# Graph network layers: relational sums of untransformed rows in a sliding buffer, relation matrices applied per group

## The chip, the cores and the metric

The program runs on one NeuronCore of a Trainium2 chip. The metric is device time in microseconds (us). Five engines work in parallel and meet at semaphores: PE (TensorE, matmuls), VectorE (DVE), ScalarE (ACT), GpSimd (POOL) and SyncE (SP, which here only issues DMAs). All arrays are in HBM; a tile in the core's memory has 128 partitions.

## The reference, cut to what matters

A graph of 12500 nodes with 212500 directed edges (100000 drawn, their reverses, and a loop at each node), sorted by destination, goes through four pre-normalised residual layers of width 128. The first is two relational convolutions with 10 relations:

```python
def _rgcn_layer(x, src, dst, edge_type, w_rel, root, bias):
    seg = dst * NUM_REL + edge_type
    sums = segment_sum(x[src], seg, num_segments=N * NUM_REL)
    cnt = segment_sum(ones, seg, num_segments=N * NUM_REL)
    mean = (sums / maximum(cnt, 1.0)[:, None]).reshape(N, NUM_REL, -1)
    return einsum('nrd,rdo->no', mean, w_rel) + x @ root + bias

edge_type = argmax(msg[:, 16:26], axis=1)
h = relu(_rgcn_layer(x, src, dst, edge_type, w_rel1, root1, b1))
return _rgcn_layer(h, src, dst, edge_type, w_rel2, root2, b2)
```

Then come a layer with 3 relations and an edge weight, two mean aggregations (which need each node's degree) with a batch norm, and a filter layer. The last three layers' computation is the same before and after.

## The kernel before

**Edges.** The edges are padded to 104 groups (`ngroups`) of 16 tiles of 128 edges; four tiles are a quad. Since edges are sorted, a quad's destinations fit a window of 128 nodes. Nodes come in 25 blocks of 512 (`nsb`).

**A gather pass.** For each of the passes 1 to 5, GpSimd issues 16 indirect DMAs a group (L988), each fetching 128 rows of 512 bytes from a table in HBM into one of two row banks. VectorE makes a 128x128 one-hot matrix per tile (edge by window position, times the edge's weight), PE multiplies rows by one-hots and sums the four tiles of a quad in one PSUM bank (L1511), and VectorE adds the window to `acc`, the transposed sums of all nodes (L2077). ScalarE stages indices and weights for each group (L1127 to L1135). GpSimd's gathers of group g wait for ScalarE's `row_staged` and for PE's products of group g - 2. Pass 6 is the filter layer; GpSimd there writes with indirect DMAs that add (L974).

**The relational layers.** Before pass 1 a counting stage runs (`count_pass`, `counting`): one-hots in bf16 and 11-row products count the edges of each relation and node. The inverse counts go through HBM and come back as three bf16 parts (`inv3`). Between the groups of that stage the first dense layer runs (`early_norm`, `early_transposes`, `early_products`): norm, relu, and the product of each node's row with all 10 relation matrices, 1280 columns a node, stored as a table with 10 rows a node (L935). An edge's table row is `10 * src + type`. In pass 1 (`LOOKUP`) ScalarE makes relation one-hots from types that SP loads (L1096, L1099), PE looks the weights 1/count up with them (L1529), and VectorE folds the weight into the one-hot (L2091) and keeps it in `wt_a` for pass 2, which also looks up the inverse degrees (L1540).

**Between passes.** Behind pass 1, the table of the second relational layer is made for all 25 blocks (`superblocks`, 12 chunks a block, L1769). Layers 2, 3 and 4 are in `FLOWS`: their dense work for a block is done inside the pass before, some groups behind the sums (`flow_step`), and only the last two blocks are left for the time after the pass (`flow_tail`).

**Setup.** SP loads the edge features in 13 chunks and VectorE takes the argmax of each (L1812 to L1815); then VectorE tests whether the edges fit the windows (L1827 to L1842). If they don't, all passes are repeated over shifted windows (`reps`).

## Time and profile before

| | us |
|---|---|
| median of 3 runs (15258.97 to 15273.86) | 15272.33 |
| span of the profiled execution | 15276.8 |
| first gather of pass 1 | 783.86 |
| pass 1, first to last gather | 2088.7 |
| from there to the first gather of pass 2 | 300.5 |
| pass 2 | 2089.6 |
| from there to the first gather of pass 3 | 117.3 |
| from the first gather of pass 3 to the end | 9896.9 |

The profile is of one execution; its own time is the span, 0.03% above the median. A row of a timeline gives start, duration, engine, line and operation, out<-in, count, and in brackets the idle time before it with what ended that. A row of a list of groups gives line, engine and operation, shapes and count, then busy us and mean ns of one, then the idle time before. A row of the windows table gives busy time and count of each engine, then the mean of the granted TensorE clock, the DMA share and GB/s.

### The profile page before, as it was taken

The page shows a single profiled execution, that of the slowest core. Times are in us where ns is not written, and L with a number is a line of the kernel's source. Part 1 is how long each engine was busy: PE and PEld are TensorE (multiplying, and loading weights), DVE is VectorE, ACT ScalarE, POOL GpSimd, SP SyncE. Part 2 cuts the span into 40 slices and gives each one's busy share as a digit, 9 for nine tenths or more (in the row PEclk, how much of TensorE's full clock was granted, in tenths as well). Part 3 has the DMA queues.
Part 4 walks back from the last instruction along what each step waited for, and adds up shares of the span by engine and source line. Part 5 has one row for each costly group of instructions (what it writes and reads, how often), then busy time and mean ns, then how long its engine had stood idle before and what let it go on. Part 6 is the DMA issues. An engine that isn't in the chain of part 4 may idle for free.

```text
span 15276.8 us, 182468 instructions
## 1 busy us (share of the span) xinstructions
PE 8330.7 (55%) x36304; PEld 6595.7 (43%) x36305; DVE 6774.9 (44%) x28198; ACT 3280.0 (21%) x7306; POOL 10729.2 (70%) x10213
## 2 busy tenths in 40 slices
PE   5744444654545434444444444343444888888877
PEld 3434444434444334444333333333333666666655
DVE  8622222255555433333333333455555544444443
ACT  3433333310000000000000000000000555555553
POOL 0077777457777567777677777777776888888882
PEclk8855555765555555555555555555555777777777
DMA  2334333432222332222222222333333677776775
GB/s 101 130 109 104 104 104 104 151 105 70 69 68 69 92 93 62 62 62 62 55 55 55 56 56 55 94 104 103 102 103 86 126 124 124 124 125 124 124 120 128
DMA packets 1136166, 1438.31 MB, mean 94 GB/s; under 512 B 215293, under 2 KB 752532, under 8 KB 1135932
## 3 DMA queue, kind: packets, MB, share of 16 engines
q0 software_dynamic: 535072, 786.82, 24.3%
q1 hardware_dynamic: 547156, 619.34, 14.0%
q10 hardware_dynamic: 53748, 30.36, 0.7%
q14 instruction: 162, 1.33, 0.0%
q8 instruction: 28, 0.46, 0.0%
HBM read 1101.27 MB, written 334.40 MB: 94 GB/s over the span
## 4 chain that ended last, share of the span: by engine, by line
POOL 54%; issue 23%; DMA 12%; PE 4%; DVE 4%; ACT 1%; POOLq 1%; ACTq 1%; DVEq 0%; SPq 0%
POOL scratch L988 25%; POOL rows L988 24%; DMA agg_dram<-scratch,sum_row 11%; POOL agg_dram L974 5%; DVE rows L1989 2%; PE ps L1769 1%; DVE scratch L1975 1%; ACTq L1110 0%; DMA table_dram<-tab_s 0%; PE ps L1511 0%; DMA rows<-table_dram,row_st 0%; PE ps L1718 0%; PE ps L1717 0%; POOLq L472 0%; PE ps L1743 0%
## 5 line engine op out<-in xcount | busy, mean ns | idle before, releaser
L988 POOL DMA_INDIRECT rows<-table_dram,row_st x4160 | 3971.7, 955 | 1487.3 <-issue 1264.9
L988 POOL DMA_INDIRECT scratch<-table_dram,row_st x4160 | 3976.3, 956 | 1267.6 <-issue 1260.6
L1511 PE MATMUL ps<-scratch 128*128 128x128 f32 x8320 | 2062.0, 427 | 2924.4 <-DMA scratch<-table_dram,row_st 2827.1
L1511 PE MATMUL ps<-tab_s,rows 128*128 128x128 f32 x8320 | 2053.9, 425 | 2932.4 <-DMA rows<-table_dram,row_st 2843.6
L1511 PEld LDWEIGHTS ps<-tab_s,rows 128*128 128x128 f32 x8320 | 1779.4, 316 | 3254.2 <-issue 1803.0
L1511 PEld LDWEIGHTS ps<-scratch 128*128 128x128 f32 x8320 | 1790.9, 318 | 3217.4 <-issue 2386.6
L2077 DVE TENSOR_TENSOR acc<-ps,acc 128x128 f32 x2080 | 608.1, 292 | 5566.5 <-PE ps L1511 5350.0
L974 POOL DMA_INDIRECT agg_dram<-scratch,sum_row x1664 | 2653.0, 1594 | 533.3 <-issue 383.8
L1127 ACT ACTIVATE row_st<-row_i 128x16 int32 (+1 forms) x520 | 110.2, 212 | 5116.8 <-PE ps L1511 5013.5
L2121 DVE TENSOR_SCALAR tab_s<-ps,rw_st 128x128 f32<-128x128 f32 x3328 | 1094.9, 406 | 145.5 <-ACT rw_st L1135 87.2
L2121 DVE TENSOR_SCALAR scratch<-ps,rw_st 128x128 f32<-128x128 f32 x3328 | 1094.6, 406 | 111.1 <-ACT rw_st L1135 71.7
L1404 PE MATMUL ps<-scratch,tab_s 128*128 128x128 f32 x3328 | 647.2, 357 | 342.3 <-DVE scratch L2243 341.4
L2091 DVE SCALAR_TENSOR_TENSOR scratch<-iota,rw_st,ps 128x128 f32<-128x128 f32 x2496 | 709.1, 346 | 222.6 <-ACT rw_st L1135 84.4
L1404 PEld LDWEIGHTS ps<-scratch,tab_s 128*128 128x128 f32 x3328 | 582.3, 263 | 388.6 <-issue 387.9
L1556 PE MATMUL ps<-scratch,wfilt 20*128 20x512 f32 x836 | 586.8, 788 | 151.7 <-DMA scratch<-in_feat 149.1
L1601 PE MATMUL ps<-scratch,rows 128*128 128x128 f32 x3328 | 597.9, 338 | 81.3 <-DVE rows L2221 69.5
L1601 PEld LDWEIGHTS ps<-scratch,rows 128*128 128x128 f32 x3328 | 549.2, 250 | 109.0 <-DVE rows L2221 60.9
L2237 DVE COPY sum_row<-etype 128x4 int32 (+1 forms) x416 | 84.8, 204 | 1150.8 <-POOLq L973 1144.7
L1564 PEld LDWEIGHTS ps<-wfilt,scratch 128*128 128x128 f32 x3336 | 584.3, 247 | 20.9
L1564 PE MATMUL ps<-wfilt,scratch 128*128 128x128 f32 x3336 | 582.5, 333 | 0.0
L935 POOL DMA_DIRECT2D table_dram<-tab_s x100 | 53.9, 539 | 688.5 <-ACT tab_s L1185 688.5
L2243 DVE SCALAR_TENSOR_TENSOR scratch<-ps,rw_st,rows 128x128 f32<-128x128 f32 x1664 | 468.6, 345 | 71.3 <-ACT rows L1363 58.6
(253 smaller groups left out, 10848.2 us busy)
## 6 DMA issues: line engine op xcount, KB each, us to landing
scratch<-in_src_row SPq DMA_DIRECT2D x832, 256.0 KB, 3.5
table_dram<-tab_s POOLq DMA_DIRECT2D x200, 640.0 KB, 3.2
scratch<-type_dram SPq DMA_DIRECT2D x416, 256.0 KB, 3.4
scratch<-in_dst_row SPq DMA_DIRECT2D x416, 256.0 KB
rows<-table_dram,row_st POOLq DMA_INDIRECT x4160, 2.5
scratch<-table_dram,row_st POOLq DMA_INDIRECT x4160, 2.5
scratch<-table_dram SPq DMA_DIRECT2D x416, 64.0 KB
agg_dram<-scratch,sum_row POOLq DMA_INDIRECT x1664
```

The source lines that it names most:

```text
L974: pool.indirect_dma_start(agg_dram[j], bass.IndirectOffsetOnAxis(ap=sum_row[:, QUAD * q + j:QUAD * q + j + 1], axis=0), sums[:, q, j * P:( ...
L988: pool.indirect_dma_start(row_banks[bank][:, u, :], None, table_dram[k], bass.IndirectOffsetOnAxis(ap=row_st[:, bank, u:u + 1], axis=0)).t ...
L1404: mm = pe.matmul(ps[q % 2][:, j * P:(j + 1) * P], same[:, u, :], msg[:, u, :], start=True, stop=True)
L1511: mm = pe.matmul(ps[bank][:, q * P:(q + 1) * P], rows[:, u, :], hot[:, u, :], start=u % QUAD == 0, stop=u % QUAD == QUAD - 1)
L1556: pe.matmul(ps[4][:], wfilt1[:], feat[:, q, :], start=True, stop=True).then_inc(f1_mm, 1)
L1564: mm = pe.matmul(ps[6 + b][:, j * P:(j + 1) * P], f_buf[:, 2, b, j * P:(j + 1) * P], W["wfilt2"][:], start=False, stop=j == QUAD - 1)
L1601: mm = pe.matmul(ps[5][:, j * P:(j + 1) * P], hotT[:, q % 2, j * P:(j + 1) * P], nodes[:, q % 2, :], start=True, stop=True)
L1989: i = dve.tensor_scalar(hot_b[:, bank, v, :], iota_b[:], rw_c[:, u % STAGES, 0, v:v + 1], None, ALU.is_equal)
L2077: dve.tensor_tensor(window, ps[bank][:, q * P:(q + 1) * P], window, ALU.add).then_inc(add_done, 1)
L2091: i = dve.scalar_tensor_tensor(out=out(u), in0=iota[:], scalar=rw[:, 0, u:u + 1], in1=looked_up(j), op0=ALU.is_equal, op1=ALU.mult, accum_ ...
L2121: one_hots(q, lambda u: dve.tensor_scalar(hot[:, u, :], ps[7][:, 0:P], rw[:, 0, u:u + 1], rw[:, 1, u:u + 1], ALU.is_equal, ALU.mult))
L2243: i = dve.scalar_tensor_tensor(out=msg[:, u, :], in0=ps[6 + q % 2][:, j * P:(j + 1) * P], scalar=rw_st[:, 1, u:u + 1], in1=picked[:, q % 2 ...
```

## The change

Passes 1 and 2 (now `UNITS`) gather the untransformed rows, one table row a node, with `src` as the row. The one-hot of a tile is 128x120: up to 12 destinations by 10 relations, with the weight 1/count in it. Four tiles' products land at their own columns in a 500-column PSUM region that a zero product has cleared, and VectorE adds the region to a sliding buffer of 288 nodes by 10 relations. While the next group's products run, PE takes 120 finished nodes out of the buffer's front and multiplies each relation's columns (every tenth) by that relation's matrix, ten products summed in PSUM (`unit_transform`); VectorE adds the 120 sums to `acc_pad` (`add_unit`); ScalarE copies the rest of the buffer to the front of a second buffer and clears its end (`keep_unit`).

The counting stage is gone. A key `10 * dst + type` per edge is written to HBM as a ring. In pass 1, for each tile, SP loads the keys from 48 edges before to 48 after the tile to all partitions, and VectorE compares them with each edge's own key and sums the matches (`count_keys`): that is the count. Degrees come in the same way from a ring of destinations, half of the quads in pass 2, half in pass 3 (`count_edges`, loads issued by ScalarE). In pass 1 VectorE makes the one-hots of the first quad, ScalarE the other three with Abs and Relu (`act_hots`).

The first dense layer has only norm, relu, root product and the store of `h`, and runs by itself ahead of the argmax. The second relational layer's dense work joins `FLOWS` with a one-column-block table, inside pass 1. The weights of passes 4 and 5 are reciprocals of the degrees, taken per group. The tests of the edges are stricter and stand first.

```diff
-SPAN = 6
-STAGES = 3
 BLOCK = 4
 LAG = 3
-FLOWS = (2, 3, 4)
+FLOWS = (1, 2, 3, 4)
 FIRST = 2
+NREL = 10
+TN = 12
+TW = TN * NREL
+QW = 500
+MARG = 48
+CW = P + 2 * MARG
+KR = (QUAD - 1) * P + CW
+BEFORE = 48
+BEYOND = 168
...
-    dict(src="", upd="", ln=True, table="wrel", rels=10, root="root1", bias="b1_0", xin=0, xout=None),
-    dict(src="relu", upd="", ln=False, table="wrel", rels=10, root="root2", bias="b1_1", xin=None, xout=None),
+    dict(src="", upd="", ln=True, table="ident", rels=1, root="root1", bias="b1_0", xin=0, xout=None),
+    dict(src="relu", upd="", ln=False, table="ident", rels=1, root="root2", bias="b1_1", xin=None, xout=None),
...
-COUNT, LOOKUP, PLAIN, FILTER = range(4)
-PASSES = [COUNT, LOOKUP, PLAIN, PLAIN, PLAIN, PLAIN, FILTER]
+NONE, UNITS, PLAIN, FILTER = range(4)
+PASSES = [NONE, UNITS, UNITS, PLAIN, PLAIN, PLAIN, FILTER]
...
+                        def load_keys(g, here):
+                            for q in range(4):
+                                sp.wait_ge(key_used, here * 4 + (q + 1))
+                                settle(sp)
+                                sp.dma_start(key_rows[q % 2], key_dram[0:1, bass.ds(g + q * BANK, KR)].broadcast_to([P, KR])
+                                             ).then_inc(key_in[q % 2], 16)
...
+                        pool.wait_ge(e_h, f + 1)
+                        pool.dma_start(table[:, f], h_early[f % 2]).then_inc(e_out[f % 2], 16)
...
+                def act_hots(here, bank):
+                    act.wait_ge(cnt_ready, here * 4 + 4)
+                    act.wait_ge(staged_in, here + 1)
+                    settle(act)
+                    hot = hots(pn)[bank]
+                    for u in range(QUAD, GROUP):
+                        act.activation(hot[:, u, 0:TW], iota[:, 0:TW], ACT.Abs, bias=rw_st2[:, bank, 0, u:u + 1], scale=-1.0
+                                       ).then_inc(abs_ready, 1)
+                        if u > QUAD:
+                            act_weigh(here, bank, u - 1)
+                    act_weigh(here, bank, GROUP - 1)
+                def act_weigh(here, bank, u):
+                    hot = hots(pn)[bank]
+                    act.wait_ge(abs_ready, here * (GROUP - QUAD) + (u - QUAD + 1))
+                    a = act.activation(hot[:, u, 0:TW], hot[:, u, 0:TW], ACT.Relu, bias=w_st[:, bank, 0, u:u + 1],
+                                       scale=w_st[:, bank, 1, u:u + 1])
+                    if u % QUAD == QUAD - 1:
+                        a.then_inc(hot_act, 1)
+                def keep_unit(n, bank, adds):
+                    act.wait_ge(units_zero, reps * (pn - 1) + r + 1)
+                    act.wait_ge(add_done, adds)
+                    act.wait_ge(unit_mm, n)
+                    settle(act)
+                    act.activation(units_of[bank][:, 0:wide - NREL * unit], units_of[1 - bank][:, NREL * unit:wide], ACT.Copy)
+                    act.activation(units_of[bank][:, wide - NREL * unit:wide], zeros[:, 0:1].broadcast_to([P, NREL * unit]), ACT.Copy
+                                   ).then_inc(unit_kept, 1)
...
+            def unit_transform(bank, n, adds, rels, inc):
+                pe.wait_ge(add_done, adds)
+                pe.wait_ge(unit_add, n)
+                source = units_of[bank][:, 0:NREL * unit].rearrange("p (n r) -> p n r", r=NREL)
+                for k in rels:
+                    mm = pe.matmul(unit_sum, W["wrel"][:, k * P:(k + 1) * P], source[:, :, k], start=k == 0, stop=k == NREL - 1)
+                if inc:
+                    mm.then_inc(unit_mm, 1)
+            def gathered_units(pn, r, g, bank, i, at):
...
+                    pe.matmul(ps[q][:, 0:QW].rearrange("p (a b) -> p a b", a=4), zeros_b[:, 0:P],
+                              zeros_b[:, 0:QW // 4].unsqueeze(1).broadcast_to([P, 4, QW // 4]), start=True, stop=False)
+                    if pn == 1 and q:
+                        pe.wait_ge(hot_act, (r * ngroups + g) * 3 + q)
+                    else:
+                        pe.wait_ge(hot_ready, base + (q + 5))
+                    pe.wait_ge(row_in[bank][q], landed + 64)
+                    for u in range(QUAD * q, QUAD * (q + 1)):
+                        j = u % QUAD
+                        to = ps[q][:, 0:TW] if j == 0 else ps[q][:, bass.ds(off[j - 1], TW)]
+                        mm = pe.matmul(to, rows[:, u, :], hot[:, u, 0:TW], start=False, stop=j == QUAD - 1)
+                    if q == 3:
+                        mm.then_inc(group_mm, 1)
+                    else:
+                        unit_transform(1 - bank, n + 1, base + 4, ((0, 1, 2, 3), (4, 5, 6), (7, 8, 9))[q], q == 2)
+                    if at is not None:
+                        flow_step(pn, r, *at, q)
...
+            def compare(q, bank, edges):
+                rows = key_rows[q % 2] if edges is None else key_rows[q % 2].bitcast(I32)
+                for j in range(QUAD):
+                    u = QUAD * q + j
+                    i = dve.scalar_tensor_tensor(out=equal[:, j, :], in0=rows[:, j * P:j * P + CW], scalar=key_st[:, bank, u:u + 1],
+                                                 in1=ones[:, 0:1].broadcast_to([P, CW]), op0=ALU.is_equal, op1=ALU.mult,
+                                                 accum_out=cnt_st[:, bank, u:u + 1])
+                i.then_inc(key_used, 1)
...
+            def add_unit(pn, r, index, entry):
+                n = dve.snap(units_done(reps, pn) + r * n_at + index)
+                to = nc.values_load_multi_w_load_instructions(
+                    at_flat[0:1, bass.ds(entry * 5 + 4, 1)], engines=[dve.engine], min_val=0, max_val=BEFORE + nacc - unit,
+                    skip_runtime_bounds_check_because="a unit's first column in acc_pad")[1]
+                dve.wait_ge(unit_mm, n + 2)
+                dve.wait_ge(unit_add, n + 1)
+                settle(dve)
+                window = acc_pad[:, bass.ds(to[0], unit)]
+                dve.tensor_tensor(window, unit_sum, window, ALU.add).then_inc(unit_add, 1)
...
+            def add_quads(pn, r, g, bank):
+                base = dve.snap(quads_before(reps, pn) + (r * ngroups + g) * 4)
+                at = nc.values_load_multi_w_load_instructions(
+                    at_flat[0:1, bass.ds(g * 5, QUAD)], engines=[dve.engine], min_val=0, max_val=wide - QW,
+                    skip_runtime_bounds_check_because="a quad's first column in its unit's buffer")[1]
+                dve.wait_ge(group_mm, (reps * (pn - 1) + r) * ngroups + g + 3)
+                dve.wait_ge(unit_kept, units_kept(reps, pn) + r * n_flush + (g + 1))
                 for q in range(4):
...
+                    dve.wait_ge(add_done, base + (q + 4))
+                    settle(dve)
+                    window = units_of[bank][:, bass.ds(at[q], QW)]
+                    dve.tensor_tensor(window, ps[q][:, 0:QW], window, ALU.add).then_inc(add_done, 1)
...
+                    def gather_group(g, bank, i, first, last, at):
+                        here = dve.snap(r * ngroups + g)
+                        gathers = dve.snap((reps * (pn - 1) + r) * ngroups + g)
+                        hot = hots(pn)[bank]
+                        if pn == 2:
+                            weights_again(g, here, bank)
+                        dve.wait_ge(staged_in, gathers + 1)
+                        if pn == 1:
+                            dve.wait_ge(cnt_ready, here * 4 + 4)
+                        settle(dve)
+                        for q in range(4):
+                            if pn == 1 and not last:
+                                count_keys(q, dve.snap(here + 1), 1 - bank)
+                            if pn == 2 or q == 0:
+                                for u in range(QUAD * q, QUAD * (q + 1)):
+                                    i = dve.tensor_scalar(hot[:, u, 0:TW], iota[:, 0:TW], rw_st2[:, bank, 0, u:u + 1],
+                                                          w_st[:, bank, 0, u:u + 1], ALU.is_equal, ALU.mult)
+                                i.then_inc(hot_ready, 4 if pn == 1 else 1)
+                            if pn == 2 and q < 2:
+                                count_edges(pn, r, g, q)
+                        if pn == 1 and not last:
+                            weights_of(g + 1, dve.snap(here + 1), 1 - bank)
+                        if pn == 2:
+                            add_edges(pn, r, g, 0)
+                        if not first:
+                            add_quads(pn, r, g - 1, 1 - bank)
+                            add_unit(pn, r, g - 1, g - 1)
+                        if at is not None and at[1] % 2:
+                            flow_step(pn, r, last, *at)
+                    walk(dve, gather_group, True)
+                    settle(dve)
+                    add_quads(pn, r, ngroups - 1, (ngroups - 1) % 2)
+                    for index in range(ngroups - 1, n_at):
+                        add_unit(pn, r, index, index)
```

## Rows read from the trace of the kernel before

**Rows 1.** The page's chain of work that ended last: shares of the span.

```profile
POOL 54%; issue 23%; DMA 12%; PE 4%; DVE 4%; ACT 1%; POOLq 1%; ACTq 1%; DVEq 0%; SPq 0%
POOL scratch L988 25%; POOL rows L988 24%; DMA agg_dram<-scratch,sum_row 11%; POOL agg_dram L974 5%; DVE rows L1989 2%; PE ps L1769 1%; DVE scratch L1975 1%; ACTq L1110 0%; DMA table_dram<-tab_s 0%; PE ps L1511 0%; DMA rows<-table_dram,row_st 0%; PE ps L1718 0%; PE ps L1717 0%; POOLq L472 0%; PE ps L1743 0%
```

**Rows 2.** Windows: counting stage, pass 1, dense stage behind pass 1.

```profile
120.00:784.00 664.00, 477.49 (x2530) 271.02 (x2530) 490.19 (x2508) 302.34 (x729) 54.03 (x101) 0.79 0.31 116
784.00:2873.00 2089.00, 973.75 (x4968) 863.95 (x4968) 595.61 (x3840) 627.52 (x1030) 1582.20 (x1664) 0.54 0.39 104
2873.00:3173.00 300.00, 253.14 (x666) 123.58 (x666) 93.63 (x163) 107.20 (x206) 53.83 (x101) 0.96 0.53 219
```

**Rows 3.** Timeline of GpSimd: first and last gathers of passes.

```profile
783.86 1.03 POOL L988 DMA_INDIRECT rows<-table_dram,row_st  x1 [20.80 <-ACT row_st L1127]
...
2872.56 0.95 POOL L988 DMA_INDIRECT scratch<-table_dram,row_st  x1 [0.30 <-issue]
...
3173.01 1.00 POOL L988 DMA_INDIRECT rows<-table_dram,row_st  x1 [8.38 <-ACT row_st L1127]
...
5379.91 0.95 POOL L988 DMA_INDIRECT rows<-table_dram,row_st  x1 [116.39 <-ACT row_st L1127]
...
9634.00 0.95 POOL L988 DMA_INDIRECT rows<-table_dram,row_st  x1 [26.31 <-ACT row_st L1127]
...
11756.15 0.95 POOL L988 DMA_INDIRECT scratch<-table_dram,row_st  x1 [0.30 <-issue]
```

**Rows 4.** Timeline of VectorE in the setup: argmax and edge tests.

```profile
17.69 1.49 DVE L1812 TENSOR_REDUCE etype<-acc 128x128 f32<-128x1280 f32 x1
...
95.39 1.03 DVE L1817 TENSOR_SCALAR etype<-etype 128x1664 f32<-128x1664 f32 x1
...
99.71 1.89 DVE L1828 TENSOR_REDUCE reps_f<-rel_dst 128x1 f32<-128x1664 f32 x1
```

**Rows 5.** Timeline of dense work between passes: root product, h, transposes.

```profile
2881.90 2.07 PE L1764 MATMUL ps<-yT,root 128*128 128x512 f32 x2 [2.83 <-ACT yT L1264]
...
5282.22 1.65 ACT L1044 ACTIVATE xn_h<-xn_h,nrm 128x128 f32<-128x128 f32 x4 [0.45 <-DVE nrm L1945]
...
5283.92 2.08 PE L1439 MATMUL ps<-ident,xn_h 128*128 128x128 f32 x8 [9.70 <-ACT xn_h L1044]
```

**Rows 6.** Single operations of passes: timeline rows, then groups by shape.

```profile
1498.93 2.05 PE L1511 MATMUL ps<-scratch 128*128 128x128 f32 x8 [3.31 <-DMA scratch<-table_dram,row_st]
...
1513.40 0.35 DVE L2091 SCALAR_TENSOR_TENSOR scratch<-iota,rw_st,ps 128x128 f32<-128x128 f32 x1 [0.65 <-DVE wt_a L2100]
...
1513.67 0.34 DVE L2091 SCALAR_TENSOR_TENSOR scratch<-iota,rw_st,ps 128x128 f32<-128x128 f32 x1
...
13019.40 0.87 DVE L2231 TENSOR_SCALAR tab_s<-scratch,rw_st 128x128 f32<-128x128 int32 x4
...
L2183 DVE TENSOR_TENSOR scratch<-scratch 128x512 f32<-128x512 f32 x418 | 287.2, 687 | 137.1 <-ACT scratch L1021 135.8
L1019 ACT ACTIVATE scratch<-scratch 128x512 f32<-128x512 f32 x418 | 262.4, 628 | 0.0
L1334 ACT ACTIVATE xn_h<-xn_h,nrm 128x128 f32<-128x128 f32 x92 | 44.0, 479 | 0.0
L1341 ACT ACTIVATE hT_s<-ps 128x128 f32<-128x128 f32 x92 | 23.6, 257 | 0.0
```

**Rows 7.** Timeline: a gather beside VectorE's keep step, one of pass 5.

```profile
4006.00 1.06 POOL L988 DMA_INDIRECT scratch<-table_dram,row_st  x1 [0.31 <-issue]
...
4006.40 0.55 DVE L1910 TENSOR_SCALAR acc<-acc,final  x1 [0.32 <-issue]
...
10134.62 1.14 POOL L988 DMA_INDIRECT rows<-table_dram,row_st  x1 [0.31 <-issue]
```

**Rows 8.** Timeline of VectorE between passes 4 and 5: setting the windows begins.

```profile
9628.48 0.06 DVE L2058 MEMSET win<- 128x1 f32 x1 [4.05 <-DMA table_dram<-scratch]
```

**Rows 9.** The page's DMA issues: KB each, median us to landing.

```profile
scratch<-type_dram SPq DMA_DIRECT2D x416, 256.0 KB, 3.4
```

More of the change, by code:

```diff
@@ L67, with shape_of_ring @@
 ROWS = ["fcb", "bout2", "bfilt2"]
+def shape_of_ring(n_nodes, n_edges):
+    edges = -(-n_edges // (GROUP * P)) * GROUP * P
+    shifts = -(-edges // CW)
+    repeats = shifts + -(-n_nodes // TN) + 1
+    ring = shifts * CW
+    copies = -(-(edges + CW * repeats + KR) // ring)
+    return edges, shifts, repeats, ring, copies
 def build(nc, d, out, n_nodes, n_edges):
@@ L77, in build @@
     n_feat = 20
-    far = 1 << nwin.bit_length()
+    ring_edges, shifts, repeats, ring, ring_copies = shape_of_ring(n_nodes, n_edges)
+    far = 1 << repeats.bit_length()
+    unit = n_nodes * GROUP * P // n_edges
+    wide = NREL * (unit + BEYOND)
+    n_flush = max(ngroups, -(-(n_nodes + BEFORE) // unit))
+    n_at = n_flush + 1
     n_units = min(4 * max(nsb - FIRST, 0), max(ngroups - 3, 0) // 4 * 4)
@@ L130, in build @@
     furthest = (4 * first_sb - 3 + (4 * (LAG - 1) if checked else 0)) * P
-    mixed = min(max(ngroups - 2, 0) // SPAN, nsb)
-    left = nsb - mixed
-    def early_total(reps):
-        return reps * mixed + left
+    assert all(-(-(SB * (f + 1) + BEFORE) // unit) < BLOCK * (LAG + f) for f in range(in_pass))
+    assert unit * n_flush <= BEFORE + nacc and unit <= 2 * P
     n_attr = -(-ntiles // P)
@@ L1025, in flow_y @@
                 p = DENSE[k]
-                act.wait_ge(add_done, adds)
+                act.wait_ge(unit_add if PASSES[k] == UNITS else add_done, adds)
                 if has_upd(p):
@@ L1687, in _ @@
[L1687 removed]
+            pe.wait_ge(e_init, nsb)
             settle(pe)
@@ new lines, in early_scales @@
+            def early_scales(f):
+                b = f % 2
+                dve.wait_ge(e_sd, f + 1)
+                dve.reciprocal(nrm_early[b][:, :, 2], nrm_early[b][:, :, 1]).then_inc(e_step, 1)
+                dve.wait_ge(e_step, f * 9 + (17 if f < nsb - 1 else 9))
+                dve.scalar_tensor_tensor(out=nrm_early[b][:, :, 3], in0=mv_early[b][:, :, 0], scalar=-1.0,
+                                         in1=nrm_early[b][:, :, 2], op0=ALU.mult, op1=ALU.mult).then_inc(e_nrm, 1)
+            for f in range(nsb + 1):
+                if f < nsb:
+                    early_stats(f)
+                if f >= 1:
+                    early_scales(f - 1)
@@ L1895, in set_final @@
                 dve.wait_ge(s_init, units(reps) * stages_with(k, has_root) + (r * in_pass if has_root(DENSE[k]) else 0) + 1)
-                dve.tensor_scalar(keep, win0[:, 0:1], (nwin - 0.5) * P, general, ALU.is_lt, ALU.mult).then_inc(once_step, 1)
+                per = TN if PASSES[k] == UNITS else P
+                end = per * (repeats - (shifts if k == 1 else 0) - 0.5)
+                dve.tensor_scalar(keep, win0[:, 0:1], end, general, ALU.is_lt, ALU.mult).then_inc(once_step, 1)
                 dve.wait_ge(once_step, n + 1)
```

1032 lines of the change are left out of this document (488 added, 544 removed).

## The prediction, made before the changed kernel was run

> **What bounds the kernel now.** I read the chain that ended last first [rows 1]: about half of the span is GpSimd's indirect gathers (L988, in two row banks), and most of the "issue" share is the pause after each of them. Then I cut the span into stages by the first and last gather of each gather pass [rows 3]. The first gather starts at 783.86 us. Pass 1 runs to 2872.56, which is 2088.7 us for 1664 gathers, a pitch of 1.256 us (0.95 busy and 0.30 issue), 20.1 us for a group of 16. Then come 300.5 us without a gather. Pass 2 runs from 3173.01 to 5262.57 (its end is the idle time of the next row counted back), 2089.6 us, the same pitch. 117.3 us follow until pass 3, and from its first gather at 5379.91 to the end of the span are 9896.9 us. Between passes 4 and 5 the pause is 27.3 us. So the four plain passes go at GpSimd's own pace, whatever the other engines do below 20.1 us a group: in pass 1 PE is busy for 974 of 2089 us, VectorE 596, ScalarE 628 [rows 2]. What other engines do counts in the 784 us ahead of pass 1 and in the pauses, where GpSimd waits.
>
> The profiled span is 15276.8 us and the median of the runs 15272.33, 0.03% apart; the sum below is made in the span and not shifted. A measurement of this kernel can tell about 0.2% (30 us) from no change.
>
> **Removed, ahead of pass 1.** The counting stage and the dense stage mixed with it fill the stretch from 120 to 784 us [rows 2]: 104 groups of one-hots and count products, 25 blocks of 1280-column tables, the inverse counts by way of DRAM. After the change this stretch holds only the row norms, the root product and the store of h itself. The new order on VectorE, which sets the first gather, is: edge checks, 25 norm blocks, 13 chunks of argmax.
> - Loads of the edges: seven of 0.85 MB, some 9 MB with what is loaded beside them. At the 219 GB/s that the dense stage reached [rows 2] that is 41 us; I take 40 (25 to 60).
> - Checks: a 1664-wide instruction is 1.89 us [rows 4]. Five subtractions and four reductions of this width, eight of a quarter of it and some twenty tiny ones: 24 us, and 6 us for the tables of offsets. VectorE is free at 70.
> - Norm blocks: VectorE needs about 2.3 us for one, ScalarE 1.65 for h, 0.6 and 0.7 for two 512-wide copies and 0.2 for the root: 3.2; PE 2.08 for four transposes and 2.07 for the root product, 4.1 at this clock [rows 5]. In the counting stage the granted clock, a mean over its two levels, was 0.79, against 0.54 in pass 1 [rows 2]; I take 3.5 us a block, bounds 2.3 and 4.2: 25 x 3.5 + 10 to fill = 97.
> - Argmax: 13 chunks from 17.69 to 95.39 are 6.0 us each [rows 4]; with the key and the copy out 6.5: 85.
>
> 70 + 97 + 85 = 252 us for the first gather (bounds 210 and 320), against 783.86.
>
> **Start of pass 1.** The first two groups' gathers take two banks and 40 us. Meanwhile VectorE writes constants and tables (12 us), the ring of keys is copied on (2.6 MB ahead of the first keys in SP's queue, 12 us at 219 GB/s), keys land (3.4 us for a load of nearly this size [rows 9]), then counts, weights and ScalarE's one-hots (20 us) precede the first products, which end near 308. The third group can start only then, 16 us late, and the next ones lose some more until the order settles. I take 40 in all, bounds 0 and 80.
>
> **A group of pass 1, engine by engine.** GpSimd issues the same 16 gathers, from a smaller table. The question is whether something else passes 20.1 us.
> - VectorE: a comparison with its sum follows the one before by 0.27 us at 128 columns [rows 6]; 96 more columns at 1.04 ns each (1.89 us for 1664 columns less 0.687 for 512, by the 1152 between [rows 4, 6]) give 0.37, x16 = 5.9. Two key buffers refilled in 3.4 us [rows 9] stretch that to 9. Four one-hots 1.0, four small weight steps 1.5, four adds of 500 columns at 0.69 [rows 6] 3.2 with waits, unit add and flow steps 1.3. About 16.
> - ScalarE: 12 one-hots by two activations, 0.48 with two pointer operands and about 0.33 with one (between 0.257 and 0.479 [rows 6]): 9.7; shift of 1680 columns and clearing of 1200 at 628 ns per 512 [rows 6]: 3.0 to 3.5; staging and flow 1.5. About 14.5. Here it stands in a queue: VectorE's adds wait for the shift, which is behind the one-hots on ScalarE.
> - PE: four products are 2.05 us [rows 6]: 16 gathered products 8.2, ten relation products 5.1, four zero fills (not in the trace; more than nothing, less than half of a 512-column product's 2.07 [rows 5]) 2.0, flow 1.0: 16.3.
> - The four sum banks are single, so the next group's products wait for the first add: a loop of 16.3 + 1.1 = 17.4.
>
> All below 20.1, so pass 1 stays at GpSimd's pace. **Pass 2** loses the degree lookups and gains eight comparisons a group; 16 one-hots read SBUF; VectorE about 14. PE has the norm and the three-relation table of the next layer, 2.6 a group instead of 1.0, loop 19.0. Passes 3 to 6 keep their pace; pass 3 has eight comparisons, the later ones a reciprocal of 16 columns hidden under 20 us of gathers.
>
> **What slows GpSimd itself.** A gather was 1.06 us instead of 0.95 when VectorE's keep step (an SBUF to SBUF tensor_scalar of 0.55) ran from its middle on: it ended 0.11 after that step [rows 7]. In pass 5, where 16 comparisons a group read two SBUF operands, gathers reach 1.14 [rows 7], and (11756.15 - 9634.00) / 1663 = 1.276 a gather [rows 3], 0.020 more, 34 us for the pass, with 16 x 0.27 = 4.3 us of such work a group. Per microsecond of it: pass 1 has 5.9 + 1.1 = 7.0, 55 us; pass 2 3.0 + 16 x 0.27 = 7.3 (four SBUF one-hots took 0.87 [rows 6], a second pointer adds some), 57; pass 3 3.0, 23. Together 135, bounds 0 and the 0.19 excess of that 1.14 gather for each. The Trainium skill (SBUF — State Buffer, Who interferes with whom) states that a VectorE operation in a two-port mode, or with two SBUF inputs, and a GpSimd operation on the shared ports shut each other out for a whole instruction. The trace agrees in kind; by the rule, estimated as a third of the gathers losing half an instruction of 0.3 us, passes 1 and 2 would lose about 83 us each and the sum would be 54 higher.
>
> **Pauses.** The 300.5 us after pass 1 are the dense stage of layer 2 (25 blocks of 1280 columns). It now flows in pass 1; two blocks stay, with one table column block, as between passes 4 and 5: 27.3. The tail of the sliding buffer is new: adds 500 wide 1.6, two more transforms of 5.1 with their adds and waits 14, larger tables than the setting of windows, which begins at 9628.48 and lets the gather go at 9634.00 [rows 8, 3], 3.5: 46.5. The pause after pass 2 gets the tail too: 117.3 + 17 = 134.
>
> **Sum.** 252 + 40 + 2088.7 + 55 + 46.5 + 2089.6 + 57 + 134 + 23 + 9896.9 = 14682.7. Forecast 14680 us; its own range 14560 to 14830 from the bounds of the start and half to one and a half of the port loss. Chance 0.56.
>
> **Rivals.**
> - Cover complete: neither port loss nor late start, first gather near 240: 14500. For it: pass 1 with 16 operations a group that read one SBUF operand shows no loss, 1.256; against it: pass 5. 0.12.
> - One of the loops passes the pace by one to two microseconds, through waits between VectorE, ScalarE and PE that I have as 1 us: 21.6 us a group in both passes costs 1.5 x 208 = 312 and hides the 112 of port loss: 14880, up to 15240. For it: margins of 1 to 4 us only. 0.20.
> - Slower, by PE: the relation products read every tenth column, which no row shows. At three times the price (15.3 instead of 5.1) the loop is 27.6 and 29.2 us: 104 x (7.5 + 9.1) - 112 = 1614 more, 16300. It ends above before from about twice the price on (23.5 us a group). Against it: where PE was busy for 72% it was granted 0.79, for 84% 0.96, for 47% 0.54 [rows 2]. 0.07.
> - Slower, by the ports: every gather of passes 1 and 2, and half of those of pass 3, loses the 0.19 that is the largest excess in pass 5: 4160 x 0.19 = 790 instead of 135: 15340. It decides from 0.176 each; the mean of pass 5 is 0.020. 0.05. This is what the Trainium skill's rule above would do here at its hardest.
>
> That the fallback with many repeats runs is excluded by the inputs: a tile of 128 edges spans at most 10 nodes (11 allowed), a node has at most 35 edges (49 allowed).
>
> Faster by over 0.2% has 0.87, within 0.2% 0.03, slower 0.10. The range 14500 to 15050 leaves out the slower cases and the upper end of the second rival.
>
> **What would show it.** First gather between 210 and 320 us; pitch 1.26 to 1.29 in passes 1 and 2 with "issue" ahead of nearly all gathers (a rival: waits for row_st or for PE's products there); gathers above 1.0 us in chains of comparisons and one-hots; a pause of 40 to 55 after pass 1. Wrong it is if GpSimd waits once a group, or if relation products take more than 0.51 at the lower clock.

## The result and the profile after

The changed kernel takes 14570.45 us (median, 14565.24 to 14572.05), the one before 15269.41 on the same chip: ratio 0.9541, 95% interval 0.9529 to 0.9554. Forecast were 14680 and a range of 14500 to 15050. The profiled execution has a span of 14568.8 us; all sums below are made in it.

The chain of work that ended last, changed kernel:

```profile
POOL 47%; issue 20%; DMA 11%; PE 2%; DVE 1%; POOLq 1%; ACTq 1%; ACT 1%; SPq 0%; DVEq 0%
```

These shares add up to 84%: the chain was followed back from the end only to 2332 us, in the last groups of pass 1, so they can't be set beside [rows 1]. In the run of the first experiment below, which differs in the comparisons alone, the chain reaches the start:

```profile
POOL 56%; issue 24%; DMA 13%; PE 3%; DVE 2%; ACT 1%; POOLq 1%; ACTq 1%; SPq 0%; DVEq 0%
```

There GpSimd and the pauses after its gathers set the end, as in [rows 1]; PE fell from 4 to 3% and VectorE from 4 to 2%. The timeline of GpSimd gives the stages (gathers now have line L1027), as [rows 3] did before:

```profile
259.38 1.04 POOL L1027 DMA_INDIRECT rows<-table_dram,row_st  x1 [81.50 <-ACT row_st L1227]
...
299.04 1.15 POOL L1027 DMA_INDIRECT scratch<-table_dram,row_st  x1 [17.54 <-ACT row_st L1227]
...
2401.61 0.95 POOL L1027 DMA_INDIRECT scratch<-table_dram,row_st  x1 [0.30 <-issue]
2446.22 0.95 POOL L1027 DMA_INDIRECT rows<-table_dram,row_st  x1 [43.65 <-ACT row_st L1227]
...
4555.49 0.95 POOL L1027 DMA_INDIRECT scratch<-table_dram,row_st  x1 [0.30 <-issue]
4674.29 0.95 POOL L1027 DMA_INDIRECT rows<-table_dram,row_st  x1 [117.85 <-ACT row_st L1227]
```

| term | before | forecast | measured |
|---|---|---|---|
| first gather | 783.9 | 252 | 259.4 |
| late start of pass 1 | 0 | 40 | 17.2 |
| pass 1 without it | 2088.7 | 2143.7 | 2125.0 |
| pause behind pass 1 | 300.5 | 46.5 | 44.6 |
| pass 2 | 2089.6 | 2146.6 | 2109.3 |
| pause behind pass 2 | 117.3 | 134 | 118.8 |
| first gather of pass 3 to the end | 9896.9 | 9919.9 | 9894.5 |
| sum | 15276.8 | 14682.7 | 14568.8 |

The late start is the one wait of 17.54 us at the second group, less the usual 0.30. Between the copy of a group's addresses by ScalarE and the gather that needs them lay 8 to 17 us in pass 1 from the fourth group on, median 15.2 of 101 groups: GpSimd waits for nobody there.

### The profile page after: what moved, and what is told of

It is laid out like the page before. It is cut to its first block, busy times and chain, and to the rows that moved or that the text cites. A ratio compares the mean times of both kernels' runs of the same rounds, so it can differ in the third digit from the quotient of the medians.

```text
span 14568.8 us, 190448 instructions
## 1 busy us (share of the span) xinstructions
PE 8339.4 (57%) x36632; PEld 6717.0 (46%) x36633; DVE 7212.7 (50%) x27393; ACT 3806.2 (26%) x8759; POOL 10684.2 (73%) x10038
## 4 chain that ended last, share of the span: by engine, by line
POOL 47%; issue 20%; DMA 11%; PE 2%; DVE 1%; POOLq 1%; ACTq 1%; ACT 1%; SPq 0%; DVEq 0%
POOL scratch L1027 21%; POOL rows L1027 21%; DMA agg_dram<-scratch,sum_row 11%; POOL agg_dram L1013 5%; PE ps L1730 0%; PE ps L1729 0%; ACTq L1178 0%; PE ps L1755 0%; POOLq L531 0%; DMA rows<-table_dram,row_st 0%; PE ps L1736 0%; PE ps L1577 0%; DMA scratch<-table_dram,row_st 0%; ACTq L1243 0%; PE ps L1532 0%
## 5 line engine op out<-in xcount | busy, mean ns | idle before, releaser
L1027 POOL DMA_INDIRECT rows<-table_dram,row_st x4160 | 4008.3, 964 | 1585.8 <-issue 1263.5
L1027 POOL DMA_INDIRECT scratch<-table_dram,row_st x4160 | 4002.2, 962 | 1286.0 <-issue 1256.9
L1577 PE MATMUL ps<-tab_s,rows 128*128 128x128 f32 x4992 | 1243.6, 429 | 1881.6 <-DMA rows<-table_dram,row_st 1783.0
L1577 PE MATMUL ps<-scratch 128*128 128x128 f32 x4992 | 1248.0, 430 | 1816.3 <-DMA scratch<-table_dram,row_st 1747.1
L2081 DVE SCALAR_TENSOR_TENSOR equal<-scratch,key_st,ones 128x224 bf16<-128x224 f32 (+1 forms) x3328 | 1312.9, 450 | 521.5 <-DMA scratch<-key_dram 257.2
L1590 PE MATMUL ps<-scratch,wrel 128*128 128x120 f32 x4240 | 1037.0, 399 | 52.7 <-DVE acc L2146 52.0
L2160 DVE TENSOR_TENSOR scratch<-ps,scratch 128x500 f32 x832 | 564.8, 679 | 988.2 <-PE ps L1615 803.4
L1615 PE MATMUL ps<-scratch 128*128 128x120 f32 x3328 | 663.9, 363 | 675.4 <-DMA scratch<-table_dram,row_st 658.1
L1615 PE MATMUL ps<-tab_s,rows 128*128 128x120 f32 x3328 | 666.1, 364 | 557.3 <-DMA rows<-table_dram,row_st 526.5
L1590 PEld LDWEIGHTS ps<-scratch,wrel 128*128 128x128 f32 x4240 | 901.0, 275 | 79.6 <-DVE acc L2146 72.8
L2257 DVE TENSOR_SCALAR tab_s<-ps,rw_st 128x128 f32<-128x128 f32 x2496 | 828.6, 404 | 149.7 <-ACT rw_st L1254 116.2
L2257 DVE TENSOR_SCALAR scratch<-ps,rw_st 128x128 f32<-128x128 f32 x2496 | 828.7, 404 | 96.0 <-ACT rw_st L1254 69.1
```

Source lines behind the costliest of these rows:

```text
L1027: pool.indirect_dma_start(row_banks[bank][:, u, :], None, table_dram[k], bass.IndirectOffsetOnAxis(ap=row_st[:, bank, u:u + 1], axis=0)).t ...
L1577: mm = pe.matmul(ps[bank][:, q * P:(q + 1) * P], rows[:, u, :], hot[:, u, :], start=u % QUAD == 0, stop=u % QUAD == QUAD - 1)
L1590: mm = pe.matmul(unit_sum, W["wrel"][:, k * P:(k + 1) * P], source[:, :, k], start=k == 0, stop=k == NREL - 1)
L1615: mm = pe.matmul(to, rows[:, u, :], hot[:, u, 0:TW], start=False, stop=j == QUAD - 1)
L2081: i = dve.scalar_tensor_tensor(out=equal[:, j, :], in0=rows[:, j * P:j * P + CW], scalar=key_st[:, bank, u:u + 1], in1=ones[:, 0:1].broadc ...
L2160: dve.tensor_tensor(window, ps[q][:, 0:QW], window, ALU.add).then_inc(add_done, 1)
```

## Experiments

Six questions were put to the chip: what lengthens the gathers, how much room PE has, what reading every tenth column costs, what held the first gather before, what holds it now, and what the second pause waits for.

**What lengthens the gathers.** The comparisons get one SBUF operand instead of two; the sums are the same.

```diff
-i = dve.scalar_tensor_tensor(out=equal[:, j, :], in0=rows[...], scalar=key_st[:, bank, u:u + 1],
-                             in1=ones[:, 0:1].broadcast_to([P, CW]), op0=ALU.is_equal, op1=ALU.mult,
-                             accum_out=cnt_st[:, bank, u:u + 1])
+i = dve.tensor_scalar(equal[:, j, :], rows[...], key_st[:, bank, u:u + 1], 0.0,
+                      ALU.is_equal, ALU.add, accum_out=cnt_st[:, bank, u:u + 1])
```

> The comparisons of the counts as TENSOR_SCALAR with a sum (one SBUF operand and a pointer) in place of SCALAR_TENSOR_TENSOR with a broadcast column of ones (two SBUF operands); nothing else changes. Theory, the second SBUF operand is what delays gathers: the time of gathers above 0.95 us falls from 36.6 us in pass 1, 21.0 in pass 2 and 17.5 in pass 3 to under 5 in each, the pitch goes to 1.256, and the whole to about 14505. Rival 1, any work of VectorE on SBUF at that moment delays them: the excess stays within a third of what it was, 14560 to 14575. Rival 2, the new form runs in a mode that holds the port more: the excess grows to 100 us or more, 14600 or above.

Measured: 14510.8 us, ratio to the kernel before 0.9499 (0.9483 to 0.9515), against 0.9541 for the change; the profiled span is 62.7 us below that of the change. The groups of gathers in pass 1 (line, count, busy us and mean ns, then idle time), first the changed kernel:

```profile
L1027 POOL DMA_INDIRECT rows<-table_dram,row_st x832 | 812.4, 976 | 334.7 <-issue 251.1 <-ACT row_st L1227 83.6
L1027 POOL DMA_INDIRECT scratch<-table_dram,row_st x832 | 806.8, 970 | 270.8 <-issue 250.6 <-ACT row_st L1227 20.3
```

and the run with one operand:

```profile
L1027 POOL DMA_INDIRECT rows<-table_dram,row_st x832 | 794.5, 955 | 334.7 <-issue 251.4 <-ACT row_st L1227 83.3
L1027 POOL DMA_INDIRECT scratch<-table_dram,row_st x832 | 792.7, 953 | 270.6 <-issue 252.3 <-ACT row_st L1227 18.3
```

1619.2 us of gathers became 1587.2. Added up over single gathers, what lies above 0.95 us went from 36.6 to 4.6 us in pass 1, from 21.0 to 5.7 in pass 2 (under 5 was expected) and from 17.5 to 0.1 in pass 3. A comparison takes as long as before (443 ns instead of 450), so it is the form with the second operand and not the time on VectorE. Pass 2's one-hots, 462 us of TENSOR_SCALAR that read SBUF and write it, cost far less: in the run with one operand the gathers that begin during a one-hot lose 4 us in all, most of what is left there. Two gathers of pass 2 in the changed kernel show how:

```profile
2517.41 1.11 POOL L1027 DMA_INDIRECT scratch<-table_dram,row_st  x1 [0.30 <-issue]
2518.83 1.07 POOL L1027 DMA_INDIRECT scratch<-table_dram,row_st  x1 [0.30 <-issue]
```

and VectorE beside them:

```profile
2517.26 0.44 DVE L2081 SCALAR_TENSOR_TENSOR equal<-scratch,key_st,ones 128x224 bf16<-128x224 int32 x1
...
2517.63 1.09 DVE L2190 TENSOR_SCALAR tab_s<-iota,rw_st,w_st 128x120 f32<-128x120 f32 x4
2518.64 0.44 DVE L2081 SCALAR_TENSOR_TENSOR equal<-scratch,key_st,ones 128x224 bf16<-128x224 int32 x1
```

Each gather begins 0.15 or 0.19 us after a comparison and ends 0.82 us after the end of that one (2517.70 to 2518.52, 2519.08 to 2519.90). A gather that no such comparison holds lasts 0.95. What counts is where in a comparison the gather begins. In pass 1, 356 of the 1664 gathers begin during a comparison, at least 0.08 us after its start, and they carry 31.6 of the 36.6 us; 90 begin within the first 0.08 us and lose nothing. With one operand 417 begin at least 0.08 us in, and none of them lasts longer than 0.96. The Trainium skill (SBUF — State Buffer, Who interferes with whom) states that a VectorE instruction with at most one SBUF input, outside the two-port modes, does not contend with GpSimd, and that one with two contends with a GpSimd instruction that reads SBUF. By that rule the new form should take the loss away, and the trace agrees: 75.1 us above 0.95 in the three passes became 10.4.

**How much room PE has.** Each relation product is issued n times, n = 2 and 3 (one execution each).

```diff
-    mm = pe.matmul(unit_sum, W["wrel"][...], source[:, :, k], start=k == 0, stop=k == NREL - 1)
+    for copy in range(n):
+        mm = pe.matmul(unit_sum, W["wrel"][...], source[:, :, k], start=k == 0 and copy == 0,
+                       stop=k == NREL - 1 and copy == n - 1)
```

> Each relation product is issued twice (20 instead of 10 a group), so the sums of the relations come out doubled. Theory, PE has room: its busy time a group goes from 13.3 us (pass 1) and 12.7 (pass 2) to about 18, under 20.1, so both passes keep their pitch of 1.29 and 1.27, and only the tails grow, by two transforms of 4.6 us at two pauses: 14580 to 14595. Rival, the loops are as near the pace as the prediction had them (17.4 and 19.0 us): 22.5 and 24.1 us a group, 104 x (2.4 + 4.0) less the 56 us of gather excess, about 610 more, 15180.

Measured: 14583.57 us. Pass 1 took 2143.6 us and pass 2 2106.9, as with single products; the pauses grew by 6.6 and 7.3. Windows in passes 1 and 2 of the changed kernel (window and length; busy time of PE, its loads, VectorE, ScalarE, GpSimd; granted clock, DMA share, GB/s):

```profile
300.00:2400.00 2100.00, 1376.98 (x6003) 1117.20 (x6003) 1176.25 (x4649) 1180.50 (x3100) 1598.68 (x1646) 0.68 0.43 115
2450.00:4550.00 2100.00, 1313.52 (x6349) 1080.56 (x6350) 1189.38 (x4446) 448.99 (x769) 1595.54 (x1656) 0.75 0.36 97
```

and with double products:

```profile
300.00:2400.00 2100.00, 1633.51 (x8074) 1431.19 (x8073) 1178.60 (x4655) 1182.33 (x3100) 1599.11 (x1644) 0.81 0.42 115
2460.00:4560.00 2100.00, 1622.70 (x8424) 1437.69 (x8425) 1189.81 (x4444) 449.95 (x769) 1594.70 (x1658) 0.85 0.35 97
```

PE has 2071 and 2075 records more in these windows, and its busy time grew only by 257 and 309 us: the mean granted clock rose from 0.68 to 0.81 and from 0.75 to 0.85. In the kernel before, with PE busy for 974 us of pass 1, it had been 0.54 [rows 2].

> Each relation product is issued three times (30 a group), the price that the third rival of the prediction put on the strided reads; the sums of the relations come out tripled. The prediction's arithmetic: loops of 27.6 and 29.2 us, 104 x (7.5 + 9.1) less the gather excess, about 16200. Theory, PE's clock rises with its work and the four-product groups shorten from 2.0 to 1.1 us: 16 gathered products 4.5, 30 relation products at 0.48 14.5, zero fills 1.5, flow 0.6, first add 1.1, 22.2 us a group: 2.1 more in 208 groups, 440, 14950 to 15100, with GpSimd waiting once a group for row_st or PE.

Measured: 14852.71 us, neither the 16200 of the prediction's arithmetic nor the 14950 to 15100 of the theory. Pass 1 took 2217.4 us, pass 2 2253.0 (75 and 144 more), the two pauses together 52 more. Waits of GpSimd in pass 2 of that run (us in total, times, longest):

```profile
POOL rows L1027 <- ACT row_st L1227: 130.7, 32, 6.2
POOL scratch L1027 <- ACT row_st L1227: 30.5, 30, 1.8
```

The long waits, 2.9 to 6.2 us, come in every fourth group, with a shorter one (up to 1.8) in the group before; in pass 1 too it is every fourth group that waits. That is the period of the flow, a block in four groups (`BLOCK`), so the pace breaks group by group, not by the mean. PE is not full there: in pass 1 it was busy for 1824 of 2100 us, and its zero products waited 111 us for VectorE's adds. It is the loop through both engines that passes the pace.

**What reading every tenth column costs.** As the run with three copies, but a product reads 120 neighbouring columns.

```diff
-        mm = pe.matmul(unit_sum, W["wrel"][...], source[:, :, k], ...)
+        mm = pe.matmul(unit_sum, W["wrel"][...], units_of[bank][:, k * unit:(k + 1) * unit], ...)
```

> As the run with three copies of each relation product, but a product reads 120 neighbouring columns of the buffer instead of every tenth (the sums are of other columns than the reference's). Theory, at the higher clock the stride has a price: the products fall from 0.395 us a record to the 0.28 of the gathered products there, 60 x 0.115 = 6.9 us less a group, both passes return to 2142 and 2109 us, the whole to 14590 to 14610. Rival, reading every tenth column costs PE nothing, the record is as long for another reason (the weight load ahead of it): 14840 to 14860 again.

Measured: 14580.15 us, 272.6 below the run with the stride (one execution each, on two chips), and the passes returned to 2141.6 and 2107.6 us. The relation products of pass 1, with stride:

```profile
L1591 PE MATMUL ps<-scratch,wrel 128*128 128x120 f32 x5943 | 1333.3, 395 | 157.1 <-DVE acc L2148 157.1
```

and without:

```profile
L1591 PE MATMUL ps<-scratch,wrel 128*128 128x120 f32 x6210 | 902.2, 310 | 42.8 <-DVE acc L2148 42.1
```

So the stride has a price, 395 against 310 ns a record, though the clock was higher with it (0.90 against 0.83). The price shows at the higher level only. In the changed kernel, x8 being four products and x6 three:

```profile
293.15 2.06 PE L1615 MATMUL ps<-tab_s,rows 128*128 128x120 f32 x8 [17.93 <-DVE tab_s L2190]
295.00 1.92 PE L1590 MATMUL ps<-scratch,wrel 128*128 128x120 f32 x8
...
299.71 1.04 PE L1615 MATMUL ps<-tab_s,rows 128*128 128x120 f32 x8
300.59 1.46 PE L1590 MATMUL ps<-scratch,wrel 128*128 128x120 f32 x6
```

The first two rows lie at the lower level (granted 0.50 from 290 to 296 us), the last two at the higher (1.00 from 299 to 303). A gathered product went from 0.52 to 0.26 us, a relation product stayed at 0.48 and 0.49. The Trainium skill (SBUF — State Buffer, Door 1: The DMA port swizzle) states that SBUF is read in lines of 16 bytes, four fp32, and that each access to a new line pays. Every tenth fp32 lies in another line, and the trace agrees at the higher level; at the lower no price shows.

**What held the first gather before.** Three runs of the kernel before: one tile of a quad counted instead of four; the first dense layer's products and copies 64 wide instead of 512 and 256; both; one execution each.

```diff
-    for v in range(QUAD * q, QUAD * (q + 1)):
+    for v in (QUAD * q,):
         i = dve.tensor_scalar(hot_b[:, bank, v, :], iota_b[:], rw_c[...], None, ALU.is_equal)
...
-    pe.matmul(ps[3 + c % 4][:, 0:b - a], hT_s[...], W[DENSE[0]["table"]][:, a:b], ...)
+    pe.matmul(ps[3 + c % 4][:, 0:64], hT_s[...], W[DENSE[0]["table"]][:, a:a + 64], ...)
```

> The kernel before, with one tile of each quad counted instead of four: a quarter of the bf16 one-hots and of the 11-row products of the counting stage; counts and so weights are not those of the reference. Theory, counting on VectorE sets the first gather at 784 us: VectorE loses 210 of its 490 us there, and the stage falls to what the dense blocks need, about 300 us for 25 (the price behind pass 1): first gather at 440 to 500 us, the whole 280 to 340 lower, 14930 to 14990. Rival, the 1280-column dense blocks set the stage: first gather above 680, the whole less than 100 lower.

> The kernel before, counting whole, but the 512- and 256-wide products of the first dense layer and their copies are 64 wide; the table's other columns are zero (the stores keep their size). With a quarter of the counting the first gather had come at 654 us, not under 500. Theory, two chains of nearly the same length run beside each other in that stage, counting on VectorE and dense blocks on PE, ScalarE and the stores, and each alone is worth little: first gather at 680 to 760. Rival, the dense blocks alone set it and counting hides under them: first gather under 600.

> Both cuts of the two runs named there: a quarter of the counting, and products and copies of 64 columns in the dense blocks, in the kernel before. Theory, two chains of nearly the same length: only both cuts together give most of it, first gather at 430 to 520 us (VectorE 285 busy, stores of 65 MB at the 219 GB/s of the dense stage 300). Rival, something third (the loads ahead, the way of the counts through HBM) holds the stage: first gather above 600.

Measured, as the first gather in each timeline, in that order:

```profile
653.79 1.03 POOL L988 DMA_INDIRECT rows<-table_dram,row_st  x1 [21.18 <-ACT row_st L1127]
```

```profile
786.63 1.03 POOL L988 DMA_INDIRECT rows<-table_dram,row_st  x1 [21.09 <-ACT row_st L1127]
```

```profile
616.39 1.03 POOL L988 DMA_INDIRECT rows<-table_dram,row_st  x1 [21.19 <-ACT row_st L1127]
```

The times were 15137.55, 15271.04 and 15110.19 us. The theories of all three runs fell (440 to 500, 680 to 760 and 430 to 520 expected). Of the rivals only the last one's held, that something third sets the stage (above 600). A quarter of the counting gives 130 us, narrow tables alone nothing, both 168 of the 525 that the change gave. Windows of the stage with both cuts:

```profile
120.00:616.00 496.00, 276.45 (x1282) 206.03 (x1282) 295.43 (x1257) 211.82 (x729) 53.34 (x100) 0.57 0.43 156
```

No engine is busy for more than 295 of 496 us. What is left is the order of the stage: 104 groups in which VectorE, PE and VectorE again hand on to each other, with a dense block woven in, and ScalarE waiting 100 us for stores of the table. That is read from the waits of that run; a version of the stage with fewer hand-overs was not run, and the stores kept their size in all three, so what share is theirs stays open. Two thirds of the gain ahead of pass 1 (357 of 525 us) came only when the whole stage went, and no one of its parts is shown to hold it.

**What holds the first gather now, and the second pause.** Three runs of the changed kernel: loads of 127, 79 and 49 partitions cut at multiples of 16; the four stores of zeros that pass 6 adds to (6.5 MB each), which ScalarE issues ahead of pass 3's first staging, issued by SyncE at the start of pass 2; and both with the comparisons of the first experiment.

```diff
-sp.dma_start(next_i[0:P - 1, :], d["dst"][1:P, :]).then_inc(edges_in, 16)
+for a, b in ((0, 112), (112, P - 1)):
+    sp.dma_start(next_i[a:b, :], d["dst"][a + 1:b + 1, :]).then_inc(edges_in, 16)
...
-if pn == 3:
-    for agg in agg_dram:
-        act.dma_start(agg[...], zeros[...]).then_inc(zeroed, 16)
+    for agg in agg_dram:
+        sp.dma_start(agg[...], zeros[...]).then_inc(zeroed, 16)
```

Two places of the changed kernel were the reason. SyncE's queue in the setup (L655 loads 127 partitions, L656 one, L657 79, L658 49), VectorE's first instruction that needs those loads, and two windows between:

```profile
2.25 0.66 SPq L655 DMA_DIRECT2D rows<-in_dst  x1
2.96 24.84 SPq L656 DMA_DIRECT2D rows<-in_dst  x1
27.84 0.79 SPq L657 DMA_DIRECT2D tab_s<-in_dst  x1
28.68 20.27 SPq L658 DMA_DIRECT2D tab_s<-in_dst  x1
```

```profile
73.23 1.89 DVE L1831 TENSOR_TENSOR rel_dst<-dst_i,first_i 128x1664 f32<-128x1664 int32 x1 [64.82 <-DMA tab_s<-in_dst]
```

```profile
28.00:48.00 20.00, 0.00 (x0) 0.00 (x0) 0.00 (x0) 0.00 (x0) 0.00 (x0) 1.00 0.06 26
49.00:53.00 4.00, 0.00 (x0) 0.00 (x0) 0.00 (x0) 0.00 (x0) 0.00 (x0) 1.00 0.50 154
```

A DMA share of 0.06 is one engine of 16, and 26 GB/s go through it: the rows of the 127 and then of the 79 partitions, one after another until 70 us. The load of 49 partitions is not so: 42 of its rows began within 2.4 us in the second window, on other engines, and the last seven from 70.4 us on, behind the 79. And ScalarE between passes 2 and 3:

```profile
4616.01 56.61 ACTq L1178 DMA_DIRECT2D agg_dram<-zeros  x4
4673.25 0.22 ACT L1227 ACTIVATE row_st<-row_i 128x16 int32<-128x16 int32 x1 [56.90 <-issue]
```

> The loads of the shifted destinations of 127, 79 and 49 partitions are cut into 112 + 15, 64 + 15 and 48 + 1. Seen in the changed kernel: VectorE waits until 73.2 us for these loads, while one DMA engine's worth of packets (25 GB/s, 0.27 us for each row of 6656 bytes) lands; 127 + 79 + 49 rows at 0.27 us are 69 us. Theory, a load whose partitions are no multiple of 16 goes through one DMA engine: VectorE begins its tests at 20 to 35 us, the first gather comes at 205 to 225 us instead of 259, and the whole is 40 to 55 us lower, 14515 to 14530. Rival, the queue is slow because of all that is loaded beside it (weights, 9 MB): first gather at 245 to 259, within 15 us of the changed kernel.

> The four stores of zeros that pass 6 adds to, issued by ScalarE behind pass 2, are issued by SyncE at the start of pass 2. Theory, ScalarE's issuing (18.4 + 19.0 + 18.8 us of the 118 us pause, ahead of the first staging) is what the pause waits for: the pause falls to 55 to 65 us, the whole to 14505 to 14520. Rival, the tail of pass 2 and the last two dense blocks end no earlier than the stores: the pause stays above 100, or the stores delay the loads and gathers of pass 2 by as much: 14555 to 14580.

> One SBUF operand in the comparisons, the split loads and the stores of zeros from SyncE together. If the three are independent, 60 (measured for the comparisons) + 45 + 57 lower than the changed kernel: 14400 to 14425. If two of them share a cover (the earlier first gather given back in the start of pass 1, or the zero stores colliding with gathers), 14450 or above.

Measured on a chip where the kernel before took 15300.02 us: 14543.42 us (ratio 0.9504, 0.9490 to 0.9519), 14545.79 (0.9507, 0.9492 to 0.9522) and 14436.19 (0.9434, 0.9421 to 0.9447). Against the 0.9541 of the change these are 0.37, 0.34 and 1.07 points, 56, 52 and 163 us; with the 0.42 of the first experiment the single ones add up to 1.13, so the three are nearly independent (0.9434 of 15269.41 us is 14405, in the expected range). With the loads cut, VectorE's first test and the first gather come 50.6 and 51.5 us earlier (the theory's rule is too wide, as the load of 49 partitions shows, but the loads of 127 and 79 carry it):

```profile
22.64 1.89 DVE L1834 TENSOR_TENSOR rel_dst<-dst_i,first_i 128x1664 f32<-128x1664 int32 x1 [14.21 <-DMA tab_s<-in_dst]
```

```profile
207.84 1.04 POOL L1030 DMA_INDIRECT rows<-table_dram,row_st  x1 [80.97 <-ACT row_st L1230]
```

With the stores moved, the pause falls to 67.3 us (2.3 over the expected range), and pass 2 keeps its 2108.2:

```profile
4553.84 0.95 POOL L1030 DMA_INDIRECT scratch<-table_dram,row_st  x1 [0.30 <-issue]
4621.17 0.95 POOL L1030 DMA_INDIRECT rows<-table_dram,row_st  x1 [66.39 <-ACT row_st L1226]
```

The three together are the fastest version that was run, below both kernels.

## Why the prediction held, and where its sizes were off

**Right.** The passes stay at GpSimd's pace: the double products moved neither pass. The port loss comes from comparisons with a second SBUF operand, as the run with one operand shows. The pause behind pass 1 came as forecast (44.6 for 46.5), and double relation products lengthened it by 6.6 us, so the tail's transforms lie in it.

**The first gather, 252 for 259.4, is two errors that cancel.** VectorE was free for the tests at 73.2 instead of 40: the loads were priced by bytes at the rate of the dense stage, and two of them (127 and 79 partitions) go through one DMA engine. The norm blocks took 69.2 us (103.52 to 172.74) for the forecast 97, 2.8 us each and not 3.5 with 10 to fill. The granted clock was 0.97 between 100 and 150 us, nearly all at the higher level, and the forecast had taken a price between those at the two levels. In the 69.2 us PE was busy for 48.3 and ScalarE for 63.5, so that it was ScalarE that set the pace. Tests (30 us) and argmax (85) were as forecast.

**The late start, 40 for 17.2.** The third group was to start late and some of the next ones too. It was the second that came late, by ScalarE: its copy of the second group's addresses stands behind twelve one-hots of the first, which wait for the counts. After that one wait nothing was late.

**The port loss, 55 + 57 + 23 for 36.3 + 19.7 + 17.5.** The step that failed is the count of what holds a gather. One-hots were put beside comparisons, at about 9 of the 55 us in pass 1 and 34 of the 57 in pass 2; with one operand in the comparisons, all that is left is 4.6 and 5.7 us. By comparisons alone, at the forecast's own times for them (614, 312 and 312 us), the loss is 0.056 to 0.063 us for each, against the 0.076 that the forecast's numbers give for pass 5. A price per microsecond hides that it matters when a gather begins: 356 gathers of pass 1 carry nearly all of its loss.

**The pause behind pass 2, 134 for 118.8.** The tail was added to 117.3, at 17 us (its parts, listed for the pause behind pass 1, add up to 19). About half of that pause was and is ScalarE issuing stores. In the kernel before:

```profile
5310.58 67.64 ACTq L1110 DMA_DIRECT2D agg_dram<-zeros  x4
```

They began 48.0 us after the last gather of pass 2, now 60.5: the tail came, at 12.5 us. But they took 56.6 us and not 67.6, which gave 11 of it back; why was not looked into. The prediction did not look at what ends that pause.

**The rest, 25.4 us less than forecast.** 5.5 of it is the loss in pass 3. Pass 5 took 2111.0 for 2122.2, with 22.7 instead of 34.3 us above 0.95 in its gathers; its comparisons are the same, with two SBUF operands in every run here, and what shifted them against the gathers was not tried. From the last gather of pass 5 to the end it was 3509.7 for 3520.7; a cause was not found, and repeated executions of one kernel differ by as much.

**The rivals.** Complete cover (14500, no port loss and no late start) came nearer in time than the forecast, 69 us off against 114, but not by its mechanism: 73.5 us of port loss and 17.2 of late start were there, so its nearness is luck. The loops between engines were given 17.4 and 19.0 us and margins of 1 to 4, by products at the lower level of the clock. PE was busy 13.3 and 12.7 us a group, and the clock rose with its work. The upper end of that rival, 15240, does not follow from its one to two microseconds: two are 304 us on the sum, 14987. At three times the relation products, the price that the slower rival had put on the stride and from which it computed 16300, the kernel took 14853 and was still faster than before. Its other half was true, for the stride does cost PE time. The rival that has each gather lose 0.19 us was off by nine times in pass 1 (36.3 us over 1664 gathers are 0.022 each). The Trainium skill's rule on shared ports, estimated at 83 us for each of passes 1 and 2, gave two to four times the loss. It named the comparisons rightly.

## What to carry to other kernels

Where one engine's pace sets a pass, work may move to the others without a price as long as no single group passes that pace; count the fullest group, not the mean, and price PE's products by the clock that the new load will be granted, strided ones apart, which stayed at 0.48 us here. Beside a GpSimd that issues gathers, count and compare on VectorE with one SBUF operand. Ahead of the first transfer and between passes, look in the issuing queues before pricing the arithmetic: in this kernel 108 us lay there.

## What the runs showed of the hardware that was not expected

A load of 127 partitions of 6656 bytes held one DMA engine at 26 GB/s, and the load behind it, of one row, took SyncE 24.84 us to issue. Cut into 112 and 15 the two loads were issued in 1.25 us and the one behind them in 0.26; with the loads of 79 and 49 partitions cut too, VectorE's wait ended 50.6 us earlier. The Trainium skill (DMA: Bandwidth & Descriptors, Why a DMA increments its semaphore by 16 and not by 1) states that a DMA uses the largest number of engines up to 16 that divides the outermost size on both sides, and one for 127 partitions. The trace agrees with 0.06 of the engines and 26 GB/s; and where the rule gives seven engines, for 49 partitions, seven of the 49 rows stood behind the busy engine and the rest did not.

Four stores of 6.5 MB took ScalarE 56.61 us to issue, in which it did nothing else; SyncE took 74.76 us for the four beside the gathers of pass 2, which got no longer.

A product that reads every tenth fp32 column took 395 ns a record at a granted clock of 0.90, one over neighbouring columns 310 at 0.83; at the lower level four such products took 1.92 us, four gathered ones 2.06.

A gather of 0.95 us that began during a comparison with two SBUF operands ended 0.82 to 0.84 us after the comparison's end (210 gathers of pass 1 that took over 1.0); one that began ahead of the comparison, or within 0.08 us of its start, lost next to nothing.
